# Deferring the broadcast of the LayerNorm statistics by one more chunk, and giving the second half of the attention residual to VectorE

### Which function is being tuned?

```python
def _layernorm(x, axis=-1, eps=1e-5):
    m = jnp.mean(x, axis=axis, keepdims=True)
    v = jnp.var(x, axis=axis, keepdims=True)
    return (x - m) / jnp.sqrt(v + eps)

# x: (2, 4096, 2048) f32; 16 heads of 128; FFN 2048 -> 5632 -> 2048
# attn: q, k, v projections, RoPE, causal softmax, output projection
# ffn:  silu(gate) * up, then down
x = x + _layernorm(attn(_layernorm(x)))
x = x + _layernorm(ffn(_layernorm(x)))
```

### What was edited?

In the first stage the statistics of chunk i are now listed before `finish(i-2)`, and the math of chunk i-1 after it. The statistics of even chunks go to `psE` as before, those of odd chunks to the first row of `psA`. Loads, stores, buffers and the body of `finish` are the same; `finish(i-2)` puts store(i-2) between load(i) and load(i+1) on SyncE, where store(i-1) was.

In the x2 stretch GpSimd, `x2c2`, `rbc2` and `bbc2` go; both halves run wholly on VectorE, one after the other, with one `x2c`. The first load of `xqs` has no wait of its own any more (its buffer no longer shares room with `ctxT` and `wos`); the second waits for the count that VectorE has reached behind h2 of the first half.

```diff
-            for i in range(10):
...
-                if i >= 1:
-                    finish(i - 1)
-                p.wtd("s", ld)
...
+            sbank = [(psE[:, 0:512], psE[:, 512:1024]), (psA[0:1, 0:512], psA[0:1, 512:1024])]
+
+            def s_prep(i):
+                p.wtd("s", lds[i])
+                if i >= 1:
+                    p.wt("s", sT, stats_tgt[i - 1])
+                s0 = p.dat("s", lambda en, b=xa[i % 3]: en.activation(xsq[:], b[:], AF.Square))
+                p.wtd("t", lds[i])
+                p.wt("t", sS, s0)
+                if i >= 2:
+                    p.wt("t", sV, pse_free[i - 2])
+                b1, b2 = sbank[i % 2]
+                for dc in range(DC):
+                    add_mm(b1, ones_cf[:], xa[i % 3][:, dc, :], dc == 0, dc == DC - 1)
+                for dc in range(DC):
+                    stats_tgt[i] = add_mm(b2, ones_c[:], xsq[:, dc, :], dc == 0, dc == DC - 1)
+
+            def math(i):
+                b1, b2 = sbank[i % 2]
+                p.wt("v", sT, stats_tgt[i])
...
+                vr[i] = p.dat("v", lambda en: en.scalar_tensor_tensor(st_b[:], st_m[:], -1.0, st_r[:], ALU.mult, ALU.mult))
...
             for i in range(10):
                 if i >= 3:
                     p.wt("y", *norm[i - 3])
...
-                ld = p.dma("y", f"xa{i % 3}", lambda en, s=srch, b=xa[i % 3]: en.dma_start(out=b[:], in_=s))
+                lds[i] = p.dma("y", f"xa{i % 3}", lambda en, s=srch, b=xa[i % 3]: en.dma_start(out=b[:], in_=s))
+                s_prep(i)
+                if i >= 2:
+                    finish(i - 2)
                 if i >= 1:
+                    math(i - 1)
+            finish(8)
+            math(9)
             finish(9)
...
             for nt in range(NT):
-                eng = "v" if nt == 0 else "g"
...
-                if nt == 0:
-                    p.wt("y", sT, stats_ready)
-                else:
-                    p.wt("y", *vx2s[0])
...
+                if nt == 1:
+                    p.wt("y", sV, sV.n)
+                xl = p.dma("y", "xqld", lambda en, n_=nt: en.dma_start(
+                    out=xqs[:], in_=xq_h[:, :, n_ * 512:(n_ + 1) * 512]))
...
-            for nt in range(NT):
-                x2cb = x2c if nt == 0 else x2c2
-                p.wt("s", *vx2s[nt])
+                p.wt("s", sV, vx2)
```

More of the change, by code:

```diff
@@ L139, in build_nc @@
         bbc = e(nc.sbuf_tensor("bbc", [128, 512], F32))
-        rbc2 = e(nc.sbuf_tensor("rbc2", [128, 512], F32))
-        bbc2 = e(nc.sbuf_tensor("bbc2", [128, 512], F32))
         gs_sb = e(nc.sbuf_tensor("gs_sb", [128, IB], F32))
@@ L177, in stats_math, with bcast_rb @@
             return p.dat("v", lambda en: en.scalar_tensor_tensor(st_b[:], st_m[:], -1.0, st_r[:], ALU.mult, ALU.mult))
-        def bcast_rb(v_ready, alt=False):
-            r_, b_ = (rbc2, bbc2) if alt else (rbc, bbc)
+        def bcast_rb(v_ready):
             p.wt("t", sV, v_ready)
@@ L184, in bcast_rb @@
             p.wt("s", sT, t2)
-            p.dat("s", lambda en, d=r_: en.copy(d[:], psC[:]))
-            return p.dat("s", lambda en, d=b_: en.copy(d[:], psD[:]))
+            p.dat("s", lambda en: en.copy(rbc[:], psC[:]))
+            return p.dat("s", lambda en: en.copy(bbc[:], psD[:]))
         def emit_ln_chunk(src_f32, dst_bf16, xb16, xsq):
@@ L219, in build_nc @@
             stats_tgt = {}
-            pse_copy = {}
+            pse_free = {}
             vr = {}
@@ L225, in build_nc @@
             store_done = {}
+            sbank = [(psE[:, 0:512], psE[:, 512:1024]), (psA[0:1, 0:512], psA[0:1, 512:1024])]
[16 more added lines that the diff above has]
+                p.wt("v", sT, stats_tgt[i])
+                p.dat("v", lambda en, a=b1: en.tensor_scalar_mul(st_m[:], a, 1.0 / D))
+                p.dat("v", lambda en: en.scalar_tensor_tensor(st_q[:], st_m[:], 1.0, st_m[:], ALU.mult, ALU.mult))
+                pse_free[i] = p.dat("v", lambda en, a=b2: en.scalar_tensor_tensor(
+                    st_q[:], a, 1.0 / D, st_q[:], ALU.mult, ALU.subtract))
+                p.wt("s", sV, pse_free[i])
+                sq = p.dat("s", lambda en: en.activation(st_q[:], st_q[:], AF.Sqrt, bias=epsb[0:1, :]))
+                p.wt("v", sS, sq)
+                if i >= 1:
+                    p.wt("v", sT, t2b[i - 1])
+                p.dat("v", lambda en: en.reciprocal(st_r[:], st_q[:]))
+                vr[i] = p.dat("v", lambda en: en.scalar_tensor_tensor(st_b[:], st_m[:], -1.0, st_r[:], ALU.mult, ALU.mult))
             def finish(j):
@@ L249, in finish @@
                     out=ln_scr[:, :, j_ * 512:(j_ + 1) * 512], in_=lno[0][:]))
+            lds = {}
             for i in range(10):
@@ L602, in build_nc @@
             pe = ph.enter_context
+            wos = [pe(nc.sbuf_tensor(f"wos{i}", [128, DC, 128], BF16)) for i in range(2)]
             v4 = pe(nc.sbuf_tensor("v4", [128, DC, 1024], BF16))
             vsq4 = pe(nc.sbuf_tensor("vsq4", [128, 1024], BF16))
-            ph_a = ExitStack()
-            wos = [ph_a.enter_context(nc.sbuf_tensor(f"wos{i}", [128, DC, 128], BF16)) for i in range(2)]
+            xqs = pe(nc.sbuf_tensor("xqs", [128, DC, 512], F32))
+            x2c = pe(nc.sbuf_tensor("x2c", [128, DC, 512], F32))
+            x2b_s = [pe(nc.sbuf_tensor(f"x2b{i}", [128, 512], BF16)) for i in range(2)]
+            x2sq_s = [pe(nc.sbuf_tensor(f"x2sq{i}", [128, 512], BF16)) for i in range(2)]
             evac_done = {}
@@ L643, in build_nc @@
             vsave = p.dat("v", lambda en: en.tensor_copy(st_ss2[:, 512:1024], psD[0:1, :]))
[L645 to L651, removed]
             x2_store = {}
-            vx2s = {}
             for nt in range(NT):
-                eng = "v" if nt == 0 else "g"
-                x2cb = x2c if nt == 0 else x2c2
-                xqb = xqs
-                if nt == 0:
-                    p.wt("y", sT, stats_ready)
-                else:
-                    p.wt("y", *vx2s[0])
-                xl = p.dma("y", f"xqld{nt}", lambda en, n_=nt, b=xqb:
-                           en.dma_start(out=b[:], in_=xq_h[:, :, n_ * 512:(n_ + 1) * 512]))
+                if nt == 1:
+                    p.wt("y", sV, sV.n)
+                xl = p.dma("y", "xqld", lambda en, n_=nt: en.dma_start(
+                    out=xqs[:], in_=xq_h[:, :, n_ * 512:(n_ + 1) * 512]))
                 if nt == 0:
@@ L669, in build_nc @@
                     vr = stats_math(from_sb=st_ss2)
[L670 to L682, removed]
-            for nt in range(NT):
-                x2cb = x2c if nt == 0 else x2c2
-                p.wt("s", *vx2s[nt])
+                sr = bcast_rb(vr)
+                p.wt("v", sS, sr)
+                p.wtd("v", xl)
+                if nt == 1:
+                    p.wtd("v", x2_store[0])
+                p.dat("v", lambda en, n_=nt: en.tensor_tensor(
+                    x2c[:], v4[:, :, n_ * 512:(n_ + 1) * 512], bcast_ap(rbc, DC, 512), ALU.mult))
+                p.dat("v", lambda en: en.tensor_tensor(x2c[:], x2c[:], bcast_ap(bbc, DC, 512), ALU.add))
+                vx2 = p.dat("v", lambda en: en.tensor_add(x2c[:], x2c[:], xqs[:]))
+                p.wt("y", sV, vx2)
+                x2_store[nt] = p.dma("y", "x2st", lambda en, n_=nt: en.dma_start(
+                    out=x2_scr[:, :, n_ * 512:(n_ + 1) * 512], in_=x2c[:]))
+                p.wt("s", sV, vx2)
                 dc_mm = {}
@@ L689, in build_nc @@
                         p.wt("s", sT, dc_mm[dc - 2])
-                    p.dat("s", lambda en, d_=dc, b=x2b_s[dc % 2], x_=x2cb: en.copy(b[:], x_[:, d_, :]))
-                    scp = p.dat("s", lambda en, d_=dc, b=x2sq_s[dc % 2], x_=x2cb: en.activation(
-                        b[:], x_[:, d_, :], AF.Square))
+                    p.dat("s", lambda en, d_=dc, b=x2b_s[dc % 2]: en.copy(b[:], x2c[:, d_, :]))
+                    scp = p.dat("s", lambda en, d_=dc, b=x2sq_s[dc % 2]: en.activation(
+                        b[:], x2c[:, d_, :], AF.Square))
                     p.wt("t", sS, scp)
@@ L697, in build_nc @@
                 vr2 = stats_math()
[L698 to L704, removed]
+                sr2 = bcast_rb(vr2)
+                p.wt("v", sS, sr2)
+                p.dat("v", lambda en, n_=nt: en.tensor_tensor(
+                    h2[:, :, n_ * 512:(n_ + 1) * 512], x2c[:], bcast_ap(rbc, DC, 512), ALU.mult))
+                p.dat("v", lambda en, n_=nt: en.tensor_tensor(
                     h2[:, :, n_ * 512:(n_ + 1) * 512], h2[:, :, n_ * 512:(n_ + 1) * 512],
-                    bcast_ap(b2, DC, 512), ALU.add))
+                    bcast_ap(bbc, DC, 512), ALU.add))
             p.barrier()
+        es_ctxT.close()
         es_hdn = ExitStack()
```

### What did one profiled run look like?

The page is one execution under the profiler, slowest core; times in us unless marked ns, Lnnn a source line. Parts: engine busy times, 40 slices in busy tenths (PEclk is TensorE's granted clock), DMA queues, the critical chain, the costliest instruction groups (busy, mean ns, idle before and its releaser), DMA issues.

```text
span 4418.4 us, 34527 instructions; the slowest of 8 cores (4387.8 to 4418.4 us)
## 1 busy us (share of the span) xinstructions
PE 3153.5 (71%) x12448; PEld 1163.6 (26%) x12448; DVE 1257.6 (28%) x1234; ACT 738.9 (17%) x780; POOL 655.5 (15%) x302
## 2 busy tenths in 40 slices
PE   4454266898888867688888887742788888878870
PEld 0111022343333333211111112310333333333330
DVE  2233251455545446422222222035000000000012
ACT  1211000000000000144444443122000000000000
POOL 0344300000000000133333331016000000000004
PEclk8666578999999988888888888965999999989885
DMA  4444393101111134211111101231333333243323
GB/s 129 118 114 114 95 171 67 56 34 56 53 56 54 56 79 69 77 38 39 38 39 38 38 20 20 48 124 38 66 58 67 57 57 67 48 95 59 56 40 114
DMA packets 183205, 294.31 MB, mean 67 GB/s; under 512 B 6656, under 2 KB 121344, under 8 KB 180864
## 3 DMA queue, kind: packets, MB, share of 16 engines
q0 software_dynamic: 44352, 102.77, 14.4%
q1 hardware_dynamic: 138688, 189.34, 13.9%
HBM read 323.54 MB, written 71.30 MB: 89 GB/s over the span
## 4 chain that ended last, share of the span: by engine, by line
PE 63%; DVE 9%; POOL 8%; DMA 8%; ACT 7%; issue 3%; another core or an unknown queue 2%; POOLq 0%; ACTq 0%; DVEq 0%; SPq 0%
PE psA L161 20%; PE psB L161 19%; PE psD L161 8%; PE psE L161 7%; PE psC L161 7%; DMA xa<-xctx 2%; DMA lns<-ln_scr 2%; POOL lno L243 2%; ACT esb L538 2%; POOL lno L245 2%; POOL esb L548 2%; DVE hdn L742 1%; ACT gt L739 1%; ACT xsq L262 1%
## 5 line engine op out<-in xcount | busy, mean ns | idle before, releaser
L161 PE MATMUL psA<-h,gsb 128*128 128x512 bf16 x1408 | 331.8, 397 | 173.2 <-DVE hdn L742 127.6
L548 POOL TENSOR_TENSOR esb<-esb,mask_sb 128x1024 bf16<-128x1024 bf16 x128 | 271.1, 2118 | 808.4 <-ACT esb L538 808.4
L161 PE MATMUL psA<-lns,wk_sb 128*128 128x512 bf16 x1024 | 246.6, 403 | 172.3 <-DMA lns<-ln_scr 97.5
L161 PE MATMUL psB<-h,usb 128*128 128x512 bf16 x1408 | 311.1, 379 | 0.0
L161 PE MATMUL psE<-xa,ones_cf 128*1 128x512 f32 x320 | 162.2, 672 | 176.5 <-ACT xsq L262 176.5
L742 DVE SCALAR_TENSOR_TENSOR hdn<-psB,us_sb,gt 128x1024 bf16<-128x1024 f32 x44 | 56.5, 1284 | 759.1 <-ACT gt L739 759.1
L548 DVE TENSOR_TENSOR esb<-esb,mask_sb 128x1024 bf16<-128x1024 bf16 x128 | 104.7, 818 | 571.0 <-ACT esb L538 571.0
L161 PE MATMUL psD<-wv_sb,lns 128*128 128x512 bf16 x1024 | 235.1, 383 | 15.8 <-DMA wv_sb<-wv 15.8
L161 PE MATMUL psE<-esb,ones_c 128*1 128x512 bf16 x768 | 243.3, 400 | 0.0
L161 PE MATMUL psC<-wv_sb,lns 128*128 128x512 bf16 x1024 | 233.0, 381 | 12.5 <-DMA wv_sb<-wv 12.5
L161 PE MATMUL psD<-esb,vsb 128*128 128x512 bf16 x512 | 160.7, 397 | 111.7 <-POOL esb L548 79.1
(11 more groups left out here) (155 smaller groups left out, 3223.6 us busy)
## 6 DMA issues: line engine op xcount, KB each, us to landing
xa<-xctx SPq DMA_DIRECT2D x8, 4096.0 KB, 25.3
gsb<-wg POOLq DMA_DIRECT2D x44, 512.0 KB, 5.3
usb<-wu POOLq DMA_DIRECT2D x44, 512.0 KB, 7.2
dsb<-wd POOLq DMA_DIRECT2D x32, 704.0 KB, 6.7
ln_scr<-lno SPq DMA_DIRECT2D x10, 2048.0 KB, 10.8
lns<-ln_scr SPq DMA_DIRECT2D x8, 2048.0 KB, 12.8
k_scr<-kout SPq DMA_DIRECT2D x128, 128.0 KB, 1.8
v_scr<-vout SPq DMA_DIRECT2D x32, 512.0 KB, 2.9
```

What stands on the lines that cost most here:

```text
L161: en.matmul(o, l, r, start=a, stop=z))
L548: en.tensor_mul(b[:], b[:], m)))
```

### What were the times without the change?

| what | value |
|---|---|
| time of the kernel, median of 2 runs | 4474.92 us (4413.04 to 4536.81) |
| the profiled execution's own time | 4420.43 us |
| its span, slowest core | 4418.4 us (cores 4387.8 to 4418.4) |
| TensorE busy | 3153.5 us (71%) |
| VectorE, ScalarE, GpSimd busy | 1257.6, 738.9, 655.5 us |
| granted TensorE clock, mean of a core | 0.854 to 0.858 |
| first `xa` load starts, first load of K weights starts | 5.26 us, 551.02 us |
| last output projection products end, first load of gate and up weights | 2902.2 us, about 3096 us |

### What was expected?

The prediction took the first stage to be bound by a chain of waits, two parallel chains becoming one. It summed 4420 + 258 (first stage) + 13 (x2 stretch) = 4691 us and predicted 4692 us, 4650 to 4790.

### Did it help?

The kernel now needs 5.6% more time.

| | before | changed |
|---|---|---|
| median of all runs beside each other | 4419.22 us (10 runs) | 4673.25 us (11 runs) |
| ratio | 1 | 1.0563 (95%: 1.0544 to 1.0581) |
| span of the profiled execution, slowest core | 4418.4 us | 4673.5 us |
| granted TensorE clock, mean of a core | 0.854 to 0.858 | 0.834 to 0.837 |

A forecast was written before the change was run, and what follows sets the result against it.

The forecast's parts named there:

- x2 stretch: Output projection to h2: VectorE saves about 41 us, but the second load waits for first-half statistics and h2: +13 us.
- Two parallel chains become one: First stage: norm(i-2) waits for norm(i-3), so two chunks take about 167 us instead of 99; +258 us.
- TensorE's list alone: First stage: the broadcast of chunk i-2, listed on TensorE behind chunk i's statistics, joins the chains; +258 us.
- Size of a link: First stage: load, square, statistics and some 6 us of broadcast and copies, 57 to 58 us with gaps.
- +258 predicted: First stage: norm(7) ends near 726 us, the stores at 810, where the next stage began at 551 before.
- The strongest way to be faster: First stage: broadcasts don't wait behind statistics, single output buffer binds, 71 us for two chunks, about 4310 us; faster 0.03.

### Why was the prediction right?

**Main cause.** The loss is one of order. The change lists the broadcast of chunk i-2 (two products on TensorE, two copies on ScalarE) behind the square and the statistics of chunk i. Those need load(i), load(i) needs the buffer that normalizing chunk i-3 frees, and so every chunk's normalizing, from the third chunk on, waits for the chunk before it plus a whole load, square and statistics. The trace of the changed kernel shows it: the row -mean/sigma of chunk 2 was ready at 206.9 us, TensorE was idle until 255.9 us, and the broadcast ran at 274.5 us, behind the statistics of chunk 4. Two chunks took 163.6 us instead of 99, and the first stage 796.4 us instead of 551.2, which is 245 of the 255 us between the two profiled executions. With that block listed ahead of the statistics again, and the deferral, the second bank and everything else as changed, the first stage took 500.9 us and the kernel 4376.62 us, 0.9905 (0.988 to 0.993) of the kernel before.

The list order is what the engines keep to. For TensorE the Trainium skill says the same (TensorE: Matmul & The Clock Gate, Step-by-step: what each phase is for): only weight loads may be pulled ahead, and products stay in program order. This case agrees: the broadcast's products, with their inputs ready, stood for 49.0 us on an idle engine and for 18.6 us more behind the statistics.

**Two parallel chains become one: right.** The prediction said that the deferral makes each chunk wait for the one before it, and read this from the order in the lists and from the buffer's wait. A ring needs both edges, and either cut opened this one. With the broadcast listed ahead again the stage took 500.9 us. With a fourth `xa` and an earlier load, and the lists as changed, it took 569.2 us; there another ring, of 95.7 us for two chunks through the single `lno` and ScalarE's list, took over.

**TensorE's list alone: incomplete.** The prediction named only the broadcast on TensorE. With the two products alone ahead of the statistics, the first stage still took 611 to 620 us on cores 4 to 7, a median of 65 us more than on the same cores before: ScalarE's list held the same edge, since the copies stood behind a square that waits for the load. The sum didn't suffer, as both lists were changed together.

**Size of a link: 1 to 2 us too long for each chunk.** A link, from the end of one chunk's normalizing to the start of the next one's, was put at 57 to 58 us, with 6 us for broadcast and copies. Measured were 55.6 and 57.0 us (222.6 to 278.1, 295.6 to 352.6), with 3.6 us from the end of the statistics to the start of normalizing. Two chunks were to take 167 us and took 163.6. From the end of the first chunk's normalizing to that of the eighth 593 us were predicted and 580.0 measured (133.86 to 713.84), which is the 13 us between +258 predicted and +245 measured.

**x2 stretch: the direction was right, the size was off.** Predicted were +13 us, from VectorE's faster passes (41 us less) and a second load of `xqs` that starts later (54 us). With the x2 part of the diff alone the kernel took 1.0015 (1.0002 to 1.0029) of its time before, some 7 us more, and the stage of output projection, x2 and h2 took 4.6 us more; in the changed kernel it was 4.7. The prediction's sum left the second load at the 24 us that it had before. There it was issued at 2947.34 us, 0.7 us behind the store of the first half (4 MB, which landed after 13.6 us); in the changed kernel that store was long done and the load took 13.86 us. This gives back 10 us. What the prediction left out is the early first load of `xqs`: it runs beside the first weight load of the output projection, which took 8.1 to 14.3 us on the chains of the eight cores, instead of 5.1 to 5.5 before.

**The strongest way to be faster** (broadcasts that don't wait behind the statistics, 71 us for two chunks, 4310 us) was not what happened in the changed kernel. With that wait taken away, by listing the whole block ahead of the statistics, the kernel did become faster, but to 4376.62 us: 90 us for two chunks, bound by load, square, statistics, broadcast and GpSimd's passes, not by the output buffer. So this price was too low: it left the load and the statistics out of the chain.

**The total.** The forecast of 4692 us is 19 us above the 4673.25 measured. The link (13 us) and the x2 stretch (8 us) were both put too high; a few us in the other stages, which the prediction put at nothing, go the other way. No large errors cancel in it.

### What carries over to other kernels?

When work is deferred to deepen a pipeline, write down each engine's list and ask what stands ahead of the deferred piece: if the piece that frees a buffer is listed behind work that needs that buffer's next load, the buffers no longer overlap anything once the first loads are used up. Check every engine that has a share in the deferred piece, not only the busiest; here moving the products alone took the two chunks from 163.6 to 118 us, and the copies with them to 90. A buffer more can hide a wrong order, but another list or buffer may then close a ring of its own: here a fourth buffer with an earlier load still left 95.7 us for two chunks. Listed in the right place, the deferral itself paid: 90 us for two chunks against 99 without it, since the math left the chain.

### What did the runs show that was not expected?

A VectorE operation on 512 elements of one partition, -mean/sigma, takes 0.68 us when GpSimd is idle; in the changed kernel it took 13.73 us when it started (193.21) during GpSimd's first pass (188.97 to 206.4), and it ended at 206.9, just behind that pass. Before, one of 12.57 us and a normalizing pass of 20.37 instead of 8.69 us lay beside GpSimd's passes in the x2 stretch. The Trainium skill describes it (SBUF — State Buffer, SBUF: two separate sides): of a VectorE operation with two SBUF inputs and a GpSimd operation that reads SBUF, the one that starts first holds a shared pair of ports for its whole instruction, and the other is blocked. The times here agree, and none of these waits was on the chain of the changed kernel's first stage.

The broadcast's products took 1.05 and 0.87 us behind the statistics of the changed kernel, at a granted clock of 1.00 (2.4 GHz), and 2.04 and 1.72 us in the kernel before, at 0.50 (1.2 GHz), where TensorE had been idle for 7.9 us of math (296.64 to 304.54 us).
